# Last stage of an attention and mixture-of-experts layer: x loaded one stage earlier, sums transposed in place, expert rows scaled on ScalarE and added on GpSimd, program written out

**Trace summary.** One profiled execution on the slowest core, in us unless ns is written; L12 is line 12 of the kernel. 1 busy time (PEld: TensorE's weight loads), 2 busy tenths in 40 slices (PEclk: granted clock), 3 DMA queues, 4 the chain that ended last, 5 costly groups with the idle time before them and its releaser, 6 DMA issues. The chain is left out here.

```text
span 1005.3 us, 18660 instructions
## 1 busy us (share of the span) xinstructions
PE 827.8 (82%) x5618; PEld 427.4 (43%) x5619; DVE 576.3 (57%) x1602; ACT 474.5 (47%) x963; POOL 363.5 (36%) x440
## 2 busy tenths in 40 slices
PE   4998430578999898999999999857999999996597
PEld 2555210123444443444444444313655555553575
DVE  3666218686878887888878888401222222221398
ACT  1333110026767676677767777852333333332242
POOL 2544141002333322333333322323655665553133
PEclk9999775569999999999999999987999999998699
DMA  3999979946666454566665520004223232231497
GB/s 119 219 247 249 99 137 121 100 174 71 76 75 77 60 64 53 55 77 76 75 77 64 65 28 3 2 7 145 81 79 84 79 84 79 79 79 58 150 302 223
DMA packets 145593, 100.37 MB, mean 100 GB/s; under 512 B 89020, under 2 KB 126268, under 8 KB 145468
## 3 DMA queue, kind: packets, MB, share of 16 engines
q1 hardware_dynamic: 136568, 80.59, 48.9%
q0 software_dynamic: 8960, 18.95, 6.1%
HBM read 63.96 MB, written 35.00 MB: 98 GB/s over the span
## 5 line engine op out<-in xcount | busy, mean ns | idle before, releaser
L735 DVE CUSTOM_DVE_ANT_0 junk<-mpsum,mask 128x128 bf16<-128x128 f32 (+7 forms) x512 | 360.3, 754 | 77.3 <-issue 70.6
L776 ACT ACTIVATE probs<-spsum 128x512 f32<-128x512 f32 x576 | 314.0, 603 | 183.9 <-PE spsum L827 177.5
L816 PE MATMUL mpsum<-ks,qs 102*128 102x512 bf16 (+3 forms) x768 | 185.4, 346 | 44.7 <-DVE cpsum L724 26.2
L827 PE MATMUL spsum<-qs,ks 105*128 105x512 bf16 (+3 forms) x768 | 201.7, 333 | 24.4 <-DMA qs<-mparts 19.2
L715 POOL TENSOR_SCALAR_AFFINE_SELECT probs<-probs 128x512 f32<-128x512 f32 x128 | 78.9, 634 | 357.1 <-ACT probs L776 354.8
L847 PE MATMUL cpsum<-probs,vs 128*17 128x256 f32 (+2 forms) x2560 | 153.6, 362 | 1.5 <-POOL probs L715 0.8
L1048 PE MATMUL gu<-w_gu,xTs 128*128 x288 | 142.1, 616 | 6.5 <-issue 4.7
L1029 DVE COPY hT<-hp 128x256 f32<-128x256 f32 x72 | 30.6, 425 | 174.4 <-PE hp L1055 174.4
L816 PEld LDWEIGHTS mpsum<-ks,qs 102*128 102x128 bf16 x768 | 70.7, 101 | 122.9 <-DVE maxima L735 37.1
L827 PEld LDWEIGHTS spsum<-qs,ks 105*128 105x128 bf16 x768 | 68.4, 98 | 114.7 <-ACT probs L776 43.9
L970 POOL DMA_INDIRECT expert_rows<-y,to_row x72 | 70.8, 983 | 82.0 <-issue 59.3
(11 more groups left out here) (121 smaller groups left out, 685.9 us busy)
## 6 DMA issues: line engine op xcount, KB each, us to landing
qk_parts<-parts SPq DMA_DIRECT2D x32, 384.0 KB, 6.0
qs<-qk_parts SPq DMA_DIRECT2D x96, 128.0 KB
ks<-qk_parts SPq DMA_DIRECT2D x96, 128.0 KB
yk<-expert_rows SPq DMA_DIRECT2D x32, 256.0 KB, 3.6
v_rows<-vt SPq DMA_DIRECT2D x32, 136.0 KB, 5.8
vs<-v_rows SPq DMA_DIRECT2D x16, 272.0 KB, 15.4
x_in<-in_x SPq DMA_DIRECT2D x8, 512.0 KB, 6.7
xn_rows<-xn SPq DMA_DIRECT2D x8, 512.0 KB, 7.8
```

The source lines that it names most:

```text
L735: last = dve.tensor_tensor_reduce(junk[:, slot, c:c + w], mpsum[:, slot, c:c + w], keep["mask"][:, S - w:S], 1.0, 3 * NEG, ALU.add, ALU.ma ...
L776: act.activation(probs[:, u % PRING, h], spsum[:, (4 * u + h) % SRING], ACT.Exp, scale=SCALE).then_inc(exp_done, 1)
L816: last = pe.matmul(mpsum[:, slot, at + c:at + e], qs[hq][0:R_MAX, h, qt * P:(qt + 1) * P], ks[hq][0:R_MAX, h, c:e], start=True, stop=True)
L827: last = pe.matmul(spsum[:, (4 * u + h) % SRING, c:c + w], ks[hq][:, h, kt * P:(kt + 1) * P], qs[hq][:, h, q0:q0 + w], start=True, stop=True)
```

**Old kernel.**

| what | value |
|---|---|
| median of three executions | 1007.87 us |
| the profiled execution: its own time, its span | 1007.0 us, 1005.3 us |
| TensorE busy over the span | 827.8 us (82%) |
| VectorE, ScalarE, GpSimd busy over the span | 576.3, 474.5, 363.5 us |
| last stage: first instruction, last VectorE addition ends | 936.11, 1002.26 us |
| last stage, 950 to 1000: TensorE clock granted | 1.00 of full |
| 930 to 940, 940 to 950: TensorE clock granted | 0.50, 0.59 of full |
| last stage, 970 to 980: PE busy, DVE busy, DMA moved | 9.81 us, 9.52 us, 308 GB/s |
| last stage: one `xb` on GpSimd, one `ctxnT` copy on ScalarE, one `sums` copy on ScalarE | 1301, 598, 1049 ns |
| last stage: the four scaled additions of a pair on VectorE | 490 ns (`acc`) and 478 ns (`done`) each |
| start of the experts, 680 to 690: DMA moved | 243 GB/s |

**Task.**

```python
xn = layernorm(x)                      # over the 256 features
# attention: causal, ALiBi bias, softmax
q, k, v = (xn @ W for W in (Wq, Wk, Wv))            # 16 heads of 16
w = softmax((where(causal, q @ k.T, NEG) + slope[h] * (j - i)) / sqrt(16))
attn = (w @ v) @ Wo + bo
# experts
logits = (xn * rsqrt(mean(xn**2) + 1e-6) / sqrt(F) * router_scale) @ router_logits
probs = softmax(logits); choices = the 2 largest
weights = probs / sum of the chosen probs
y[e] = (gelu(xn @ gate[e]) * (xn @ up[e])) @ linear[e] * per_expert_scale[e]
ffn = sum over the 2 chosen experts of weights * y[e]
out = x + attn + ffn
```

**Patch.** The experts' SyncE program now also issues four loads of 1 MB each that bring all of x into SBUF, after the weights and ahead of the fifth tile's slot map. In the last stage TensorE transposes the sums from where attention left them, without ScalarE's copy. ScalarE scales the four expert rows of a pair (`yw`), GpSimd adds the two choices (`y01`), and VectorE makes two additions (`acc`, `done`) where it made one addition and four scaled additions. Expert rows and weights go through four buffers, as before. The loop over batches is written out, with other waits. On VectorE, normalise(n+1) is now followed by total_up(n); TensorE's order is turn_back(n), turn(n+1), project(n-1), as before.

```diff
@@ -944,6 +944,9 @@
                 sp.dma_start(w_down[:, e * DH:(e + 1) * DH], ins["w_down"][:, e * DH:(e + 1) * DH]).then_inc(w_in, 16)
             sp.dma_start(last_weights["w_o"][:, :, :], ins["w_o"]).then_inc(last_weights["in"], 16)
             sp.dma_start(last_weights["bias"][:, :], ins["bo"].partition_broadcast(P)).then_inc(last_weights["in"], 16)
+            x_rows = ins["x"].rearrange("(g p) d -> p g d", p=P)
+            for g in range(0, NT, KT):
+                sp.dma_start(last_weights["x"][:, g:g + KT], x_rows[:, g:g + KT, :]).then_inc(last_weights["x_in"], 16)
             with sp.Fori(0, NST // RR - 1) as i:
                 for m in range(RR):
                     from_rows(RR * (i + 1) + m, m)
...
-        NP, PB = NT // 2, KT // 2
-        LOADS = 4
+        NP = NT // 2
+        YR = 4
+        LOADS = 3
-        sums = sb("sums", [P, PB, NQ, 2 * P])
-        xr = sb("xr", [P, PB, 2, D])
-        wts = sb("wts", [P, PB, 2, 2])
+        xr, x_in = last_weights["x"], last_weights["x_in"]
+        wts = sb("wts", [P, YR, 2, 2])
-        yk = sb("yk", [P, PB, 2, 2, D])
+        yk = sb("yk", [P, YR, 2, 2, D])
+        yw = sb("yw", [P, 2, 2, 2, D])
+        y01 = sb("y01", [P, 2, 2, D])
-        acc = sb("acc", [P, 3, 2, D])
+        acc = sb("acc", [P, 2, 2, D])
...
         @block.sync
         def _(sp):
+            def load(n):
+
+                if n >= YR:
+                    sp.wait_ge(yw_ready, n - YR + 1)
+                for k in range(2):
+                    sp.dma_start(yk[:, n % YR, k], y_rows[k][:, 2 * n:2 * n + 2, :]).then_inc(loaded[n % YR], 16)
+                sp.dma_start(wts[:, n % YR], keep["weight"][:, :, 2 * n:2 * n + 2]).then_inc(loaded[n % YR], 16)
+
+            for n in range(YR):
+                load(n)
+            for n in range(NP):
+                if n + YR < NP:
+                    load(n + YR)
+                sp.wait_ge(pair_done, n + 1)
+                sp.dma_start(out_rows[:, 2 * n:2 * n + 2, :], done[:, n % 2]).then_inc(out_done[n % 2], 16)
             for i in range(2):
-                sp.sem_inc(out_done[i], 16)
-
-            def load(b, p):
-                g = 2 * (PB * b + p)
-                sp.dma_start(xr[:, p], x_rows[:, ds(g, 2), :]).then_inc(loaded[p], 16)
-                for k in range(2):
-                    sp.dma_start(yk[:, p, k], y_rows[k][:, ds(g, 2), :]).then_inc(loaded[p], 16)
-                sp.dma_start(wts[:, p], keep["weight"][:, :, ds(g, 2)]).then_inc(loaded[p], 16)
-
-            def store(b, p):
-                sp.wait_ge(pair_done, PB * b + p + 1 + RING)
-                sp.dma_start(out_rows[:, ds(2 * (PB * b + p), 2), :], done[:, p % 2]).then_inc(out_done[p % 2], 16)
-
-            for p in range(PB):
-                load(0, p)
-            with sp.Fori(0, B - 1) as b:
-                for p in range(PB):
-                    store(b, p)
-                    load(b + 1, p)
-            for p in range(PB):
-                store(B - 1, p)
-            for i in range(2):
-                sp.wait_ge(out_done[i], 16 + 16 * (NP // 2))
+                sp.wait_ge(out_done[i], 16 * (NP // 2))
 
         @block.gpsimd
         def _(pool):
-
             pool.wait_ge(w_in, 32)
-            with pool.Fori(0, B) as b:
-                for p in range(PB):
-                    pool.wait_ge(loaded[p], 16 * LOADS * (b + 1))
-                    pool.wait_ge(pair_done, PB * b + p + 1)
-                    pool.tensor_tensor(xb[:, p % 2], xr[:, p], bias[:, :].rearrange("p (a d) -> p a d", a=1).to_broadcast([P, 2, D]), ALU.add).then_inc(xb_ready, 1)
+            pool.wait_ge(x_in, 16 * (NT // KT))
+            for n in range(NP):
+                if n >= 2:
+                    pool.wait_ge(acc_ready, n - 1)
+                pool.tensor_tensor(xb[:, n % 2], xr[:, 2 * n:2 * n + 2, :], bias[:, :].rearrange("p (a d) -> p a d", a=1).to_broadcast([P, 2, D]), ALU.add).then_inc(xb_ready, 1)
+                pool.wait_ge(yw_ready, n + 1)
+                if n >= 2:
+                    pool.wait_ge(pair_done, n - 1)
+                pool.tensor_tensor(flat(y01[:, n % 2]), flat(yw[:, n % 2, 0]), flat(yw[:, n % 2, 1]), ALU.add).then_inc(y01_ready, 1)
 
         @block.tensor
         def _(pe):
-            pe.sem_inc(norm_ready, 1)
             pe.wait_ge(w_in, 32)
 
-            def turn(b, p):
-
-                p, b = p % PB, b + p // PB
-                pe.wait_ge(staged, PB * b + p + 1)
-                pe.wait_ge(norm_ready, PB * b + p + 1)
+            def turn(n):
+                b, p = n // (KT // 2), n % (KT // 2)
+                if n > 0:
+                    pe.wait_ge(norm_ready, n)
                 for t in range(2):
                     for q in range(NQ):
-                        last = pe.transpose(sumsT[:, t, P * q:P * (q + 1)], sums[:, p, q, P * t:P * (t + 1)], keep["ident"][:, :])
+                        last = pe.transpose(sumsT[:, t, P * q:P * (q + 1)], keep["ctxT"][:, NQ * b + q, P * (2 * p + t):P * (2 * p + t + 1)], keep["ident"][:, :])
                 last.then_inc(sumsT_ready, 1)
 
-            def turn_back(b, p):
-
-                p, b = p % PB, b + p // PB
-                pe.wait_ge(norm_ready, PB * b + p + 2)
+            def turn_back(n):
+                pe.wait_ge(norm_ready, n + 1)
                 for t in range(2):
                     for dh in range(DH):
-                        last = pe.transpose(backT[:, p % 2, D * t + P * dh:D * t + P * (dh + 1)],
+                        last = pe.transpose(backT[:, n % 2, D * t + P * dh:D * t + P * (dh + 1)],
                                             ctxn[:, t].rearrange("p h w -> p (h w)")[:, P * dh:P * (dh + 1)], keep["ident"][:, :])
                 last.then_inc(backT_ready, 1)
 
-            def project_pair(b, p):
-                p, b = p % PB, b + p // PB
-                pe.wait_ge(ctxnT_ready, PB * b + p + 1)
+            def project_pair(n):
+                pe.wait_ge(ctxnT_ready, n + 1)
+                if n >= 2:
+                    pe.wait_ge(acc_ready, n - 1)
                 for t in range(2):
                     for dh in range(DH):
-                        last = pe.matmul(proj[:, p % 2, D * t:D * (t + 1)], ctxnT[:, p % 2, t, P * dh:P * (dh + 1)], w_o[:, dh],
+                        last = pe.matmul(proj[:, n % 2, D * t:D * (t + 1)], ctxnT[:, n % 2, t, P * dh:P * (dh + 1)], w_o[:, dh],
                                          start=dh == 0, stop=dh == DH - 1)
                 last.then_inc(proj_ready, 1)
 
-            turn(0, 0)
-            turn_back(0, 0)
-            turn(0, 1)
-
-            def body(b, p):
-                if exists(b, p):
-                    turn_back(b, p)
-                    if exists(b, p + 1):
-                        turn(b, p + 1)
-                project_pair(b, p - 1)
-
-            pairs(pe, body)
+            turn(0)
+            for n in range(NP):
+                turn_back(n)
+                if n + 1 < NP:
+                    turn(n + 1)
+                if n > 0:
+                    project_pair(n - 1)
+            project_pair(NP - 1)
 
         @block.scalar
         def _(act):
-            def stage(b, p):
-
-
-                p, b = p % PB, b + p // PB
-                act.activation(sums[:, p], keep["ctxT"][:, ds(NQ * b, NQ), 2 * P * p:2 * P * (p + 1)], ACT.Copy).then_inc(staged, 1)
-
-            stage(0, 0)
-            stage(0, 1)
-
-            def turned(b, p):
-                    act.wait_ge(backT_ready, PB * b + p + 1)
-                    act.wait_ge(pair_done, PB * b + p + 1)
-                    act.activation(ctxnT[:, p % 2].rearrange("p t c -> p (t c)"), backT[:, p % 2], ACT.Copy).then_inc(ctxnT_ready, 1)
-                    if exists(b, p + 2):
-                        stage(b, p + 2)
-
-            with act.Fori(0, B - 1) as b:
-                for p in range(PB):
-                    turned(b, p)
-            for p in range(PB):
-                turned(B - 1, p)
+            def turned(n):
+                act.wait_ge(backT_ready, n + 1)
+                if n >= 2:
+                    act.wait_ge(proj_ready, n - 1)
+                act.activation(flat(ctxnT[:, n % 2]), backT[:, n % 2], ACT.Copy).then_inc(ctxnT_ready, 1)
+
+            def weighted_rows(n):
+                act.wait_ge(loaded[n % YR], 16 * LOADS * (n // YR + 1))
+                if n >= 2:
+                    act.wait_ge(y01_ready, n - 1)
+                for k in range(2):
+                    for t in range(2):
+                        last = act.activation(yw[:, n % 2, k, t], yk[:, n % YR, k, t], ACT.Copy, scale=wts[:, n % YR, k, t:t + 1])
+                last.then_inc(yw_ready, 1)
+
+            weighted_rows(0)
+            for n in range(NP):
+                turned(n)
+                if n + 1 < NP:
+                    weighted_rows(n + 1)
 
         @block.vector
         def _(dve):
-            dve.sem_inc(pair_done, RING)
             dve.wait_ge(w_in, 32)
 
-            def normalise(b, p):
```

(76 more changed lines are left out.)

**Estimate beforehand.** TensorE and VectorE taking turns in the last stage was to set the period, 6.1 us a pair instead of 3.5. The sum was 1007.9 + 33 + 9 (experts), with a little for the clock: 1052 us, range 1033 to 1078.

**Outcome.** Run time went up by 5.1%.

The changed kernel took 1059.58 us (median of ten executions, 1055.18 to 1063.13) against 1008.38 us for the kernel before on the same chip (median of ten, 1002.8 to 1013.22). The ratio is 1.0511, with a 95% interval of 1.0482 to 1.054. The two profiled executions have spans of 1057.1 us and 1005.3 us. Their difference of 51.8 us divides as follows, by start times read in the two traces. One execution of this study, 1064.95 us of the kernel before with VectorE's order alone changed, was in a slower state; it stands in the median given for that kernel and not in its ratio.

A forecast was written before the change was run, and what follows sets the result against it.

The forecast's parts named there:

- the lost lead: Last stage: normalise(n+2) stands behind total_up(n), so TensorE and VectorE take turns; fourteen longer periods, +36 us.
- The period at full clock: Last stage: one pair takes 6.1 us instead of 3.5, from TensorE's 3.40 us plus VectorE's work and handing over.
- TensorE nearly full in the kernel before: Last stage before the change: TensorE busy 3.40 us of the 3.5 us steady period, with VectorE as full.
- The clock: Last stage: TensorE busy little over half; if its clock stays lower, a round costs up to 3 us more.
- a little: Unsized allowance for TensorE's clock, added to 1007.9 + 33 + 9 to reach 1052 us.
- the forecast had 33: Last stage's share of the sum, in us: +36 for fourteen periods, with 2 to 3 given back.
- x in the experts: Experts: 4.2 MB of x queue ahead of the fifth tile's slot map; slack covers less than half, +9 us.
- some 15 us at 243 GB/s: Experts: time the 4.2 MB of x take in the queue ahead of the fifth tile's slot map.
- Its slack: Experts: fifth tile's gather began at 690.02, rows first needed at 697.62; covers less than half of x's delay.
- The staging copy's removal: Last stage: the dropped copy (1.05 us), with waits of the first pairs, gives back 2 to 3 us.

**Why the prediction was right, and where its sum was off.**

The forecast was 1052 us (1033 to 1078), slower; the kernel took 1059.58 us against 1008.38 us.

**The main cause, the lost lead: right.** On VectorE, the normalising of pair n+2 now stands behind the total of pair n, the total waits for the projection at the end of TensorE's round, and TensorE's next round waits for the normalising. So the two engines take turns. In the trace of the changed kernel, a full-clock round is 3.29 us of TensorE alone and then 2.61 us of VectorE alone. Two runs show the cause. With the lead put back and all else of the change kept, the kernel took 1006.66 us, ratio 0.9993 (0.9959 to 1.0028) to the kernel before. With nothing changed in the kernel before but the order of the two pieces, it took 1057.57 us, ratio 1.0469 (1.0381 to 1.0556). So the order alone costs as much as the whole change, and makes all of the last stage's loss. The scaling on ScalarE, the addition on GpSimd, the transposing in place and the written-out program make none of it: with the lead put back the last stage took 60.7 us, less than the 68.0 us before. The 8 to 10 us that the early load of x costs the experts are about what these gain, so they hardly show in the total.

**The period at full clock: right in size.** Forecast was 6.1 us (3.40 of TensorE, 0.70 and about 0.65 for the additions, 0.36 + 0.76 for normalising, 0.2 of handing over); it is 5.90 us. The second addition took 0.69 us. TensorE's part was 3.29 us and not 3.40; that figure had been read off the chain of the kernel before, with small waits in it. One reading behind the sum was wrong: the forecast called TensorE nearly full in the kernel before. With the lead put back in the changed kernel, TensorE runs without a gap at the full clock, and the same instructions take 3.04 us a pair. What set the 3.5 us period before was VectorE, whose instructions for a pair follow one another without a gap from one `acc` to the next at 970.69 us:

```profile
967.13 0.68 DVE L1274 TENSOR_TENSOR acc<-proj,xb 128x512 f32<-128x512 f32 x1
967.85 0.88 DVE L1278 SCALAR_TENSOR_TENSOR acc<-yk,wts,acc 128x256 f32<-128x256 f32 x2
968.65 0.87 DVE L1282 SCALAR_TENSOR_TENSOR done<-yk,wts,acc 128x256 f32<-128x256 f32 x2
...
970.69 0.69 DVE L1274 TENSOR_TENSOR acc<-proj,xb 128x512 f32<-128x512 f32 x1
```

The data moved did not set it: with the lead put back and x loaded pair by pair in the last stage, the kernel moved as much a pair as the kernel before, at 335 GB/s, and took 3.04 us.

**The clock: the term that was mis-sized.** The forecast named it, as the reason for a long upper range, and put "a little" in the sum for it, 2 us (1052 less 1049.9). It is worth 11 to 13 us. Eight of thirteen periods took 7.25 to 7.81 us instead of 5.90 us; the mean is 6.89 us. From 950 to 1040 us the granted clock was 0.78 to 0.89, where it had been 1.00 before from 950 to 1000 us. The page "TensorE: Matmul & The Clock Gate" of the Trainium skill, section "HAM oscillation — how this bites in real kernels", tells of a kernel whose bursts of products are split by waits, so that the next burst starts at the lower clock, and whose clock swings between the levels. This trace agrees in part: in eight of the thirteen periods the clock fell to 0.50 while TensorE waited 2.65 us for VectorE, as just before 980.00 us, and most of the next round ran at that level, with the eight transpositions of the sums at 1.71 us instead of 0.87; in the other five it stayed at 1.00. Filling this wait with products that nobody reads brought the clock to 1.00 from 980 to 1040 us, twelve of thirteen periods to 5.90 or 5.91 us, and the kernel to 1048.37 us, 11 us less. The last stage with the step that leads into it lost 44.5 us (45.6 - 1.1) in the two traces, where the forecast had 33. Thirteen periods of 5.90 us instead of 3.50 make 31 us of it, near the forecast, and the clock the other 13 (6.89 less 5.90, thirteen times).

**x in the experts: +9 us forecast, +10.7 us in the trace; the wait was right, its sizes partly by luck.** The forecast saw the fifth tile's slot map wait behind 4.2 MB in the same queue. That is so: the gather for it started 10.3 us after the slot map's issue instead of 5.5 us, the issue itself came after 10.07 us of issuing x, and TensorE stood 9.10 us. Counted from the experts' first transposition, that gather came 14.3 us later than before, the fifth tile's transposition 9.4 us and the first scatter 9.7 us. The forecast had some 15 us at 243 GB/s, but 4.2 MB at that rate are 17.3 us, and from 680 to 694 us the changed kernel moved 344 GB/s. Its slack, the 7.6 us from 690.02 to 697.62, counted the time that a gather takes to land, 2.7 us here (700.91 to 703.65); 4.9 us were free. These slips nearly cancel in the +9. The page "DMA: Bandwidth & Descriptors" of the Trainium skill, section "Queues, rings and completion order", has descriptors taken in ring order on each DMA engine, though completion is not in order between transfers; this fits a map of 1 KB that lands only with the bulk ahead of it. What the forecast did not see is that the scatters to HBM, one after the other, set the pace of this stage from the first of them on: they start 3.22 to 3.25 us apart, where TensorE in the kernel before went from the fourth tile to the fifth in 3.02 us (694.60 to 697.62). So a late first scatter was not made up: from first to last the scatters took 233.9 us, and 232.9 before. And a load of x beside them costs too: with x in sixteen pieces of 256 KB, the stall was gone, but beside fifteen of the pieces the scatters were 3.68 to 3.97 us apart, the experts still took 254.0 us instead of 246.3, and the kernel took 1060.05 us, no less. With the lead back, leaving out fifteen sixteenths of x brought the experts to 246.8 us from 254.8. With the lead back and x loaded in the last stage, they took 244.4 us. The last stage took 59.5 us so, 60.7 us with x loaded ahead (on another chip), and 58.6 us with the one piece ahead. So the early load bought the last stage 1 us at most.

**The gains of the change: real, and hidden.** The staging copy's removal is the 1.1 us between the stages. With the lead kept, the lighter VectorE lets the last stage run at TensorE's 3.04 us a pair instead of 3.50, and it took 60.7 us instead of 68.0. The early load of x, 8.5 us in the experts of that trace (254.8 to 246.3), takes this back, so that the kernel with the lead is level with the one before.

**What to carry to other kernels.**

When two engines feed each other in a loop, write down what each one's next piece waits for, in program order, before counting busy time: a piece that feeds the other engine must stand ahead of the piece that waits for it. Here two busy engines went from 3.5 us a pair to 6.9 us (5.9 us at the full clock) with less work on one of them, because one piece had moved one place. Count the clock too: an engine that waits in every round may run part of its rounds at half rate, and that is a term of the sum. And a bulk load is not free under a busy stage: see what small transfers stand behind it, and whether another transfer sets the stage's pace.

**What the runs showed of the hardware that was not expected.**

- The lower clock came in an irregular order. With 3.29 us of work and a 2.61 us wait in each full-clock round, periods of 5.90 us and of 7.25 to 7.81 us followed one another, five and eight of thirteen. In the kernel before with the order alone changed, where TensorE waited longer in a round (3.56 us), the clock was 0.87, 0.89 and 1.00 in the three stretches of 30 us from 950 to 1040 us, higher than in the changed kernel. Why is left open.
- GpSimd's addition of the bias took 1.78 us in the changed kernel's last stage and 1.30 us before. The timeline of the changed kernel has it start with VectorE's addition of two SBUF tiles:

```profile
972.24 0.69 DVE L1256 TENSOR_TENSOR done<-y,acc 128x512 f32<-128x512 f32 x1
972.29 1.78 POOL L1160 TENSOR_TENSOR xb<-x_rows,bias 128x512 f32<-128x512 f32 x1 [4.25 <-DVE acc L1251]
```

  The page "GPSIMD Engine Reference" of the Trainium skill, section "Key points", has GpSimd contend with VectorE's instructions that have two SBUF inputs, and the 0.48 us fits that. With the lead put back GpSimd is busy 39.87 of 40 us, with 1.80 + 1.26 us of additions in a period of 3.04 us, so it is as near to being the limit there as TensorE.
- With the lead put back and x loaded pair by pair in the last stage, that stage moved 335 GB/s at a period of 3.04 us, where the kernel before had moved 308 GB/s from 970 to 980 us.
